# All heads' attention steps as one sequence, one product beside every second step

## The edit

`bounded_plan`, `bounded_schedule` and `last_use` are rewritten, and the loops over heads become one loop over all 16 x 72 steps. The ring's places run on from head to head. A product is put beside a step only when the step before had none (or when it is over three steps behind), and a turn goes beside the steps that have no product; a product that starts block b + 2 has the turn of block b ahead of it at the latest. The product of a diagonal is listed two steps later than it was. Products and turns of a head may stand beside steps of the next one. On DVE the mask of a step comes ahead of the copies and divisions listed for that step. The number of instructions of each kind stays as it was.

```diff
 def bounded_plan():
     full = [(qb, kt) for qb in reversed(range(QB)) for kt in range(GT * qb)]
     steps, products = [], []
     for f in range(0, len(full), ST):
-        tiles = full[f:f + ST]
-        steps.append((tiles, f % RING))
-        for qb, kt in tiles:
+        steps.append((full[f:f + ST], f))
+        for qb, kt in full[f:f + ST]:
             if kt % GT == GT - 1:
                 products.append((len(steps) - 1, qb, kt // GT))
-        for qb, kt in tiles:
+        for qb, kt in full[f:f + ST]:
             if kt == GT - 1:
                 steps += [(qb, 0), (qb, 1)]
-                products.append((len(steps) - 1, qb, qb))
+                products.append((len(steps) + 1, qb, qb))
     steps += [(0, 0), (0, 1)]
-    products.append((len(steps) - 1, 0, 0))
-    return steps, products
-STEPS, PRODUCTS = bounded_plan()
+    products.append((len(steps) + 1, 0, 0))
+    return steps, sorted(products, key=lambda m: m[0]), len(full)
+STEPS, PRODUCTS, TILES = bounded_plan()
 NB, NP = len(STEPS), len(PRODUCTS)
-def is_diag(u):
-    return isinstance(STEPS[u][0], int)
 PLACE = {t: n for n, t in enumerate((qb, kt) for qb in reversed(range(QB)) for kt in range(GT * qb))}
+MADE_BY = {m[1:]: n for n, m in enumerate(PRODUCTS)}
 ENDS = [max(m for m in range(NP) if PRODUCTS[m][1] == qb) for qb in reversed(range(QB))]
 STARTS = [min(m for m in range(NP) if PRODUCTS[m][1] == qb) for qb in reversed(range(QB))]
+def is_diag(u):
+    return isinstance(STEPS[u][0], int)
+def block_of(m):
+    return QB * (m // NP) + QB - 1 - PRODUCTS[m % NP][1]
 def bounded_schedule():
-    ready = [("V", m) for m in range(NP)]
-    beside, turns, issued = {u: [] for u in range(1, NB + 1)}, {}, set()
-    for u in range(1, NB + 1):
-        while True:
-            block = QB - 1 - PRODUCTS[ready[0][1]][1] if ready else QB
-            due = sorted(n for n in turns if turns[n] < u or u == NB or n == block - 2)
-            late = ready and PRODUCTS[ready[0][1]][0] < u - 2
-            if beside[u] and u < NB and not late:
-                break
-            if due and (not ready or PRODUCTS[ready[0][1]][0] >= u or due[0] == block - 2 and ready[0][1] in STARTS):
-                beside[u].append(("T", due[0]))
-                del turns[due[0]]
-            elif ready and PRODUCTS[ready[0][1]][0] < u:
-                m = ready.pop(0)[1]
-                beside[u].append(("V", m))
-                issued.add(m)
-                if m in ENDS:
-                    turns[ENDS.index(m)] = u + 1
-            elif due:
-                beside[u].append(("T", due[0]))
-                del turns[due[0]]
-            else:
-                break
-    assert not ready and not turns
+    last = NB * H
+    ready = [(NB * (m // NP) + PRODUCTS[m % NP][0], m) for m in range(NP * H)]
+    beside, turns, at = {u: [] for u in range(1, last + 1)}, {}, 0
+    for u in range(1, last + 1):
+        def turn_due():
+            return min(turns, default=None)
+        def product_due():
+            return ready and (ready[0][0] < u or u == last)
+        def product():
+            m = ready.pop(0)[1]
+            beside[u].append(("V", m))
+            if m % NP in ENDS:
+                turns[block_of(m)] = u + 1
+        def turn(b):
+            beside[u].append(("T", b))
+            del turns[b]
+        b = turn_due()
+        if b is not None and ready and block_of(ready[0][1]) == b + 2:
+            turn(b)
+            b = turn_due()
+        if product_due() and (u - at > 1 or ready[0][0] < u - 3):
+            product()
+            at = u
+        elif b is not None and turns[b] < u:
+            turn(b)
+        while u == last and (ready or turns):
+            product() if ready else turn(turn_due())
     return beside
 BESIDE = bounded_schedule()
-def last_use(u):
+def last_use(step):
+    h, u = divmod(step, NB)
     if is_diag(u):
-        n = QB - 1 - STEPS[u][0]
-        qb = QB - 1 - (n - 2) % QB
-        return [m for m in range(NP) if PRODUCTS[m][1:] == (qb, qb)][0], n < 2
-    tiles, _ = STEPS[u]
-    f = PLACE[tiles[-1]]
-    older = [t for t in PLACE if PLACE[t] % RING in [PLACE[x] % RING for x in tiles]]
-    before = [t for t in older if PLACE[t] < PLACE[tiles[0]]]
-    use = max(before or older, key=lambda t: PLACE[t])
-    return [m for m in range(NP) if PRODUCTS[m][1:] == (use[0], use[1] // GT)][0], not before
+        b = QB * h + QB - 1 - STEPS[u][0] - 2
+        return NP * (b // QB) + MADE_BY[QB - 1 - b % QB, QB - 1 - b % QB] if b >= 0 else None
+    tiles = [TILES * h + PLACE[t] - RING for t in STEPS[u][0]]
+    order = list(PLACE)
+    uses = [NP * (f // TILES) + MADE_BY[order[f % TILES][0], order[f % TILES][1] // GT] for f in tiles if f >= 0]
+    return max(uses, default=None)
...
-        def region(u):
+        def region(h, u):
             if is_diag(u):
                 qb, part = STEPS[u]
                 return diag[(QB - 1 - qb) % 2][:, 2 * GW * part:min(2 * GW * (part + 1), DIAG_W)]
-            tiles, place = STEPS[u]
+            tiles, first = STEPS[u]
+            place = (TILES * h + first) % RING
             return ring[:, place * GW:(place + len(tiles)) * GW]
         def bounded_scalar(act):
@@ -577,15 +584,12 @@
                     row = qs[s][half + SROWS:half + SROWS + 1, :].rearrange("o (g t) -> o g t", t=GW)
                     nc.scalar.dma_start(row.bitcast(F32), shift_row[:, :].bitcast(F32).unsqueeze(1).to_broadcast([1, G, GW])).then_inc(rows_in, 16)
-            def body(h, i, j, last):
-                for u in range(NB):
-                    act.wait_ge(psS_ok, NB * h + u + 1)
-                    m, head_before = last_use(u)
-                    act.wait_ge(p_free, NP * (h + (0 if head_before else 1)) + m + 1)
-                    dst = region(u)
-                    nc.scalar.activation(dst, flat(scores[(NB * h + u) % BUFS])[:, 0:dst.shape[1]], ACT.Exp).then_inc(p_ok, 1)
-            rolled(act, body)
+            for step in range(NB * H):
+                act.wait_ge(psS_ok, step + 1)
+                if last_use(step) is not None:
+                    act.wait_ge(p_free, NP + last_use(step) + 1)
+                dst = region(*divmod(step, NB))
+                nc.scalar.activation(dst, flat(scores[step % BUFS])[:, 0:dst.shape[1]], ACT.Exp).then_inc(p_ok, 1)
...
-            def copy(h, n):
-                dve.wait_ge(p_free, NP + NP * h + ENDS[n] + 1)
+            def copy(m):
+                n = block_of(m)
+                dve.wait_ge(p_free, NP + m + 1)
                 v.tensor_copy(osb[n % 2][:, :], psO[n % 2][:, :]).then_inc(o_ok, 1)
...
-            def body(h, i, j, last):
-                for u in range(NB + 1):
-                    for kind, n in BESIDE.get(u, []):
-                        if kind == "T":
-                            divide(h, n)
-                        elif n in ENDS:
-                            copy(h, ENDS.index(n))
-                    if u < NB and is_diag(u):
-                        mask(h, u)
             dve.sem_inc(o_free, 2)
-            rolled(dve, body)
+            for step in range(NB * H + 1):
+                if step < NB * H and is_diag(step % NB):
+                    mask(*divmod(step, NB))
+                for kind, n in BESIDE.get(step, []):
+                    if kind == "T":
+                        divide(*divmod(n, QB))
+                    elif n % NP in ENDS:
+                        copy(n)
...
-                    place = [PLACE[(qb, GT * kg + c)] % RING for c in range(GT)]
+                    made = [u for u in range(NB) if not is_diag(u) and (qb, GT * kg + GT - 1) in STEPS[u][0]][0]
+                    pe.wait_ge(p_ok, NB * h + made + 1)
+                    place = [(TILES * h + PLACE[(qb, GT * kg + c)]) % RING for c in range(GT)]
                     operands = [ring[:, f * GW:(f + 1) * GW] for f in place]
...
-            def body(h, i, j, last):
-                for u in range(1, NB + 1):
-                    n = u + BUFS - 1
-                    if n < NB:
-                        score(h, i, j, n)
-                    elif not last:
-                        score(h + 1, i, j + 1, n - NB)
-                    for kind, n in BESIDE[u]:
-                        if kind == "T":
-                            turn(h, n)
-                        else:
-                            values(h, j, n)
             pe.sem_inc(p_free, NP)
             pe.wait_ge(clear, CLEARED)
             pe.wait_ge(ones_in, ONES)
             pe.wait_ge(rows_in, 4 * 16)
             for u in range(BUFS):
-                score(0, 0, 0, u)
-            rolled(pe, body)
+                score(0, u)
+            for step in range(1, NB * H + 1):
+                if step + BUFS - 1 < NB * H:
+                    score(*divmod(step + BUFS - 1, NB))
+                for kind, n in BESIDE[step]:
+                    if kind == "T":
+                        turn(*divmod(n, QB))
+                    else:
+                        values(*divmod(n, NP))
```

(48 more changed lines are left out.)

## The program it belongs to

```python
x = x + attention0(layernorm(x))     # causal softmax attention, 16 heads, D = 16
x = x + experts0(layernorm(x))       # 16 experts and a shared one
x = x + linear_attention(layernorm(x))
x = x + experts1(layernorm(x))       # 8 experts, top two
# attention0, for each head:
scores = einsum('qd,kd->qk', q / sqrt(D), k)
scores = where(q_pos >= k_pos, scores, -inf)
out = softmax(scores) @ v
```

## Baseline

| | |
|---|---|
| median of 3 executions | 2763.38 us (2762.68 to 2764.3) |
| the profiled execution, its own time | 2764.2 us |
| span of its profile | 2762.1 us |
| PE busy | 2366.4 us (86%) |
| ACT busy | 1551.6 us (56%) |
| DVE busy | 1223.5 us (44%) |
| mean granted TensorE clock | 0.946 |

### One profiled run, no edit

One profiled execution on the slowest core, in us unless ns is written; L12 is line 12 of the kernel. 1 busy time (PEld: TensorE's weight loads), 2 busy tenths in 40 slices (PEclk: granted clock), 3 DMA queues, 4 the chain that ended last, 5 costly groups with the idle time before them and its releaser, 6 DMA issues. The chain is left out here.

```text
span 2762.1 us, 38366 instructions
## 1 busy us (share of the span) xinstructions
PE 2366.4 (86%) x15087; PEld 1351.0 (49%) x15087; DVE 1223.5 (44%) x2496; ACT 1551.6 (56%) x2199; POOL 637.9 (23%) x543
## 2 busy tenths in 40 slices
PE   8689989898988898998778857999678998947998
PEld 4323323233323232233467646888535554527997
DVE  5312222222222222222456654655367777665654
ACT  4488888888888888888442123555322322214554
POOL 0000000000000000000113353776424344433553
PEclk9899999999999999999979978999889999968999
DMA  5453333333222233330310013566300000033442
GB/s 194 151 66 46 47 46 47 47 47 46 35 35 37 33 47 46 47 47 1 112 50 23 19 58 98 143 152 169 66 31 16 31 16 24 24 101 87 107 111 47
DMA packets 107284, 176.18 MB, mean 64 GB/s; under 512 B 18776, under 2 KB 80728, under 8 KB 104024
## 3 DMA queue, kind: packets, MB, share of 16 engines
q1 hardware_dynamic: 87064, 145.61, 24.9%
q0 software_dynamic: 19968, 27.96, 5.8%
q10 hardware_dynamic: 64, 0.07, 0.0%
HBM read 123.96 MB, written 49.18 MB: 63 GB/s over the span
## 5 line engine op out<-in xcount | busy, mean ns | idle before, releaser
L586 ACT ACTIVATE att_ring<-att_scores 128x1024 f32<-128x1024 f32 x896 | 863.0, 1055 | 172.0 <-PE att_scores L653 172.0
L653 PE MATMUL att_scores<-att_qs,att_ks 49*128 49x512 f32 (+3 forms) x2304 | 466.0, 447 | 19.8 <-DMA att_ks<-att_one_row 16.3
L677 PE MATMUL att_psO<-att_ring,att_vs 128*32 128x512 f32 x3584 | 479.0, 607 | 0.0
L653 PEld LDWEIGHTS att_scores<-att_qs,att_ks 49*128 49x128 f32 x2304 | 211.7, 184 | 542.6 <-ACT att_ring L586 323.4
L604 DVE COPY att_osb<-att_psO 128x512 f32<-128x512 f32 x128 | 88.6, 692 | 743.0 <-PE att_psO L677 743.0
L738 POOL COPY att_vs<-values_vall 128x544 f32<-128x544 f32 x16 | 10.7, 667 | 1062.0 <-PE att_psO L677 1061.7
L677 PE MATMUL att_psO<-att_diag,att_vs 128*32 128x128 f32 (+3 forms) x1024 | 144.2, 446 | 99.7 <-DVE att_diag L600 99.7
L586 ACT ACTIVATE att_diag<-att_scores 128x1024 f32<-128x1024 f32 (+1 forms) x256 | 172.9, 755 | 40.0 <-PE att_scores L653 40.0
L2387 PE MATMUL lin_psA<-lin_spread,lin_kexp 128*128 128x512 f32 x256 | 133.3, 649 | 4.3 <-POOL lin_spread L2075 1.2
L2075 POOL TENSOR_TENSOR lin_spread<-lin_qsT,const_head 128x1024 f32<-128x1024 f32 x64 | 120.2, 1899 | 71.5 <-issue 36.5
L600 DVE TENSOR_TENSOR att_diag<-att_diag,const_tri 128x256 f32<-128x256 f32 x256 | 105.8, 424 | 54.3 <-ACT att_diag L586 50.1
(11 more groups left out here) (362 smaller groups left out, 3590.1 us busy)
## 6 DMA issues: line engine op xcount, KB each, us to landing
att_qs<-qparts_dram SPq DMA_DIRECT2D x90, 256.0 KB, 9.6
att_ks<-kparts_dram SPq DMA_DIRECT2D x90, 256.0 KB, 20.3
experts_w<-L_ffn_w SPq DMA_DIRECT2D x16, 1024.0 KB, 7.0
qparts_dram<-qkv_part SPq DMA_DIRECT2D x16, 512.0 KB, 4.3
kparts_dram<-qkv_part SPq DMA_DIRECT2D x16, 512.0 KB, 5.0
first_o<-L_ffn_Wg SPq DMA_DIRECT2D x16, 512.0 KB, 3.8
first_o<-L_ffn_Wu SPq DMA_DIRECT2D x16, 512.0 KB, 4.8
first_o<-L_ffn_Wd SPq DMA_DIRECT2D x16, 512.0 KB, 6.6
```

The lines of the kernel that those rows point to most:

```text
L586: nc.scalar.activation(dst, flat(scores[(NB * h + u) % BUFS])[:, 0:dst.shape[1]], ACT.Exp).then_inc(p_ok, 1)
L653: ins = t.matmul(flat(scores[(NB * h + u) % BUFS])[:, at:at + GW - q0], ks[j % NSTK][half:half + SROWS + 1, kt * P:(kt + 1) * P], qs[j % N ...
L677: ins = t.matmul(psO[n % 2][32 * c:32 * c + 32, GW - p.shape[1]:], vs[j % 2][:, GT * kg + c, :], p, start=m in STARTS and (qb > 0 or c == ...
```

## Measured

Change in run time: -4.0%.

| | before | after |
|---|---|---|
| median | 2763.48 us (2762.68 to 2764.3) | 2653.57 us (2652.29 to 2654.72) |
| the profiled execution, its own time | 2764.2 us | 2654.72 us |
| span of its profile | 2762.1 us | 2652.9 us |
| first to last exponential of the attention (starts) | 134.5 to 1335.1 us | 134.4 to 1231.5 us |
| the same for one of 16 heads | 75.0 us | 68.6 us |

The ratio is 0.9602, 95% interval [0.9586, 0.9619]: 109.9 us less, where 163 were forecast. The attention gave 1200.6 - 1097.1 = 103.5 us of it. The rest lies behind the last exponential: from there to the end of the span it is 1427.0 us before and 1421.4 us after.

The account below looks back on a forecast made before the run. ACT's exponentials bound the attention, with PE close to being the bound after the change. Going from 75.0 to 64.8 us a head over 16 heads gains 163 us; 2763.4 - 163 gives 2600 us, range 2582 to 2628.

Parts of the forecast that it names:

- the wait: At a change of blocks the diagonal product waits 1.03 us on PE for the second mask; ACT idles 1.49 us.
- ScalarE's own need: ACT in the attention without any idle time: (1200 - 212)/16 = 61.8 us a head.
- the sum of TensorE's work: PE's work in the attention: 28 x 1.66 + 8 x 2.24 = 64.4 us a head.
- TensorE's own pace: PE's work in the attention, with durations overlapping a little: 63 to 64 us a head.
- the diagonal's scores: Scores of a diagonal on PE, estimated at 0.55 us each, eight a head.
- The loss from two paces: Long blocks bound by ACT, short by PE: 1 us a head added for that and bank waits at the head's end.
- three score buffers between: Three score buffers stand between the long blocks bound by ACT and the short ones bound by PE; 1 us added.
- The new sequence itself: At the end of heads: no head ends with several products and turns in a heap; no separate size given.
- The forecast danger: Later products make ACT wait for diagonal buffers; each block loses 1.64 us, not 1.49: 2782 us, chance of slower 0.02.

## Looking back

### Why the prediction missed: the wait was the right one, TensorE's pace was put too low

**The main cause.** The kernel is 109.9 us faster because TensorE's diagonal product no longer waits for the second diagonal mask, which VectorE ran only after the division of the block before. The product waited 1.03 us for it at six changes of blocks a head (96 waits, 99.7 us), held up the next scores, and left ScalarE idle for 1.49 us; that hole is now 0.31 + 0.29 us, and ScalarE's idle time in the attention fell from 212.0 to 102.2 us. With nothing but the mask moved ahead, in the old sequence, the kernel took 2647.5 us (ratio 0.9590 [0.9574, 0.9606]), as good as the whole change (0.9602 [0.9586, 0.9619]). The prediction named this wait, and that step was right.

**ScalarE's own need**, put at 61.8 us a head, was right: (1097.1 - 102.2)/16 = 62.2 us.

**The step that failed is the sum of TensorE's work.** It was put at 64.4 us a head (28 times two steps and a product, and eight diagonals with a turn at 2.24 us), cut to "63 to 64" because the durations "overlap a little", with 1 us added for the loss where the two engines take turns as the bound: 64.8 us. Measured: 68.6 us. Both terms were too small.

- *TensorE's own pace.* With each exponential cut to half its columns (part of the attention is then not computed), so that ScalarE could not hold it back, a head took 65.8 us, not 63 to 64. The cut had no row behind it. Two entries of the sum were also low. A turn was taken at its own 0.65 us; but it splits two scores that take 0.66 us back to back into two of 0.43 us, so score, turn, score take 1.44 us, and the turn costs 0.78. The diagonal product itself was put slightly too high, at 1.04 us where it takes 0.98 from its start to the next score (640.00 to 640.98 us). The estimate of 0.55 us for the diagonal's scores had no row behind it but held: in the run with halved exponentials a block of six other products and a diagonal took 634.61 - 622.35 = 12.26 us, which leaves 12.26 - 6 x 1.66 = 2.30 us for the diagonal, and 2.30 - 0.98 - 0.78 = 0.54 us for its scores. The last block's product has three fillers beside it (matmuls of an all-zero tile, `att_none`) and takes 1.62 us from its start to the next score (619.43 to 621.05 us), where 1.04 was taken:

```profile
619.43 0.63 PE L678 MATMUL att_psO<-att_diag,att_none 128*32 128x512 f32 x3
...
619.90 1.22 PE L680 MATMUL att_psO<-att_diag,att_vs 128*32 128x512 f32 x7
...
621.05 0.49 PE L655 MATMUL att_scores<-att_qs,att_ks 49*128 49x512 f32 x2
```

The two diagonal products in the run with halved exponentials:

```profile
622.35 1.04 PE L682 MATMUL att_psO<-att_diag,att_vs 128*32 128x512 f32 x8
...
634.61 1.04 PE L682 MATMUL att_psO<-att_diag,att_vs 128*32 128x512 f32 x8
```

With these, and 1.62 - 0.98 = 0.64 us more for the last block's product, the sum is 28 x 1.66 + 8 x 2.30 + 0.64 = 65.5 us, against 65.8 measured.

- *The loss from two paces.* The other 68.6 - 65.8 = 2.8 us a head arise because TensorE is held to ScalarE's 1.83 us a pair in the long blocks (products at 632.25 and 634.08 us, 1.83 apart), and cannot work ahead for the turns and short blocks, where it needs more than ScalarE. The prediction had "three score buffers between" absorb all but part of 1 us of this. The runs showed that the buffers hold too little: a turn and the diagonal product come within 2.5 us of each other, and ScalarE starves for 0.31 us even in the long blocks, then waits 0.29 us for the product that clears its place in the ring. With a ring of 16 tiles in place of 12 a head took 67.1 us, so 1.5 of the 2.8 us lay in the ring, which the prediction did not count. The rest of this account is read from the traces; more score buffers were not tried, so what they would give is open. TensorE held to ScalarE's pace, in the kernel after:

```profile
632.25 1.07 PE L680 MATMUL att_psO<-att_ring,att_vs 128*32 128x512 f32 x8
...
634.08 1.06 PE L680 MATMUL att_psO<-att_ring,att_vs 128*32 128x512 f32 x8
```

Together 3.8 us a head, 61 us, less some 6 us by which the rest of the kernel was shorter, of unknown cause; the miss is 53.6 us.

**The new sequence itself** was credited with part of the gain ("no head ends with several products and turns in a heap"). The heap did go: with the mask alone moved, a change of heads still had holes of 0.64, 0.38, 2.33 and 0.37 us, 3.72 us together; with the full change its holes, from the last block's diagonal to the first steady run, are these, in the timeline of ScalarE:

```profile
613.79 1.30 ACT L592 ACTIVATE att_diag<-att_scores 128x256 f32<-128x256 f32 x2 [0.19 <-PE att_scores L655]
615.34 0.38 ACT L592 ACTIVATE att_diag<-att_scores 128x256 f32<-128x256 f32 x1 [0.24 <-PE att_scores L655]
...
617.00 1.02 ACT L592 ACTIVATE att_ring<-att_scores 128x1024 f32<-128x1024 f32 x1 [0.37 <-PE att_scores L655]
619.10 1.30 ACT L592 ACTIVATE att_diag<-att_scores 128x1024 f32<-128x1024 f32 x2 [1.07 <-PE att_psO L680]
...
621.59 2.04 ACT L592 ACTIVATE att_ring<-att_scores 128x1024 f32<-128x1024 f32 x2 [0.27 <-PE att_scores L655]
624.25 2.04 ACT L592 ACTIVATE att_ring<-att_scores 128x1024 f32<-128x1024 f32 x2 [0.62 <-PE att_scores L655]
626.67 1.02 ACT L592 ACTIVATE att_ring<-att_scores 128x1024 f32<-128x1024 f32 x1 [0.38 <-PE att_scores L655]
627.99 7.44 ACT L592 ACTIVATE att_ring<-att_scores 128x1024 f32<-128x1024 f32 x8 [0.29 <-PE att_psO L680]
```

That is 3.43 us: the one hole of 2.33 us is gone, but smaller ones took its place, and only 0.3 us a head is saved. It was given back at the changes of blocks, 0.38 us with the mask alone and 0.60 with the full change, where the later diagonal product leaves the ring of 12 tiles full. With the mask alone moved the attention took 1090.4 us, with the full change 1097.1 us, so at 12 tiles the new sequence brought nothing beyond the removed wait. With 16 tiles the changed kernel took 2631.7 us (ratio 0.9528 [0.9513, 0.9544]), some 20 us less. Whether the old sequence with the mask moved would also gain from 16 tiles was not run; ScalarE had no wait for a product there. With the diagonal product back at its own step and 12 tiles the changed kernel took 2649.5 us (0.9590 [0.9577, 0.9603]): the ring waits vanished, and waits for scores took their place (65.7 to 99.6 us).

**The forecast danger**, that later products make ScalarE wait for buffers, was real (36.5 us in 80 waits), but small beside the 1.49 us holes it was to replace. It was sized at one wait a block for the diagonal buffers. Those waits come once a change of heads, 1.07 us each (16 us in all), and the others are for places in the ring, about 0.3 us each. And the mask's new place was not needed beside the new list: with the mask put back behind the copies and divisions of its step, the changed kernel took 2656.6 us (0.9626 [0.9610, 0.9642]). At a change of blocks the new list has the division after the second mask in any case (masks done at 637.29 us, division from 638.51), and the product starts 1.54 us after the mask. Either part of the change removes the wait.

The Trainium skill's page "Perfetto Trace Analysis", section "Optimization Strategy", says that the same gap repeated over a stretch can mean too few buffers for the next tile. The traces agree for the ring: the repeated 0.29 us wait for the product went with four more tiles. For the 0.31 us wait for scores ahead of it they do not: it stayed with 16 tiles.

### What to carry to other kernels

Before crediting a new schedule, move the one instruction that ends the wait: in one engine's list, a short operation that another engine waits for belongs ahead of a long chain that nobody waits for yet. When the wait is gone, the next bound can lie above the larger of two engines' averages. Where the slower engine changes within a loop, adding the larger of the two in each part gives an upper estimate: here 65.8 us of TensorE, and 28 x (1.83 - 1.66) us more for the pairs at ScalarE's pace, make 70.6 us a head. The buffers span part of it, and 68.6 us was measured. Price an interleaved operation by the time from start to start of its neighbours, with and without it. Bound an engine's own pace by halving the other's work.

### What the runs showed of the hardware

A score step (two matmuls on different row halves of the array) takes 0.42 to 0.43 us from start to start when another kind of work follows it, and two such steps in a row only 0.66 us (in the kernel after, 638.56 to 638.99 us, and 640.98 to 641.64 us). A score step that stands alone between other work thus takes about 0.1 us more than half of such a pair.

PE's busy share did not tell a TensorE that is held up from one that is not: 99.3% against 99.8% over 850 us, with 4% more matmuls done in the second. The Trainium skill's "Perfetto Trace Analysis", section "Identifying the Most-Contended Engine", warns that matmul busy share is no good measure of how close TensorE is to its roofline. These two traces agree in so far as the share moved by half a percent where the rate moved by 4%.
